# Query rows of a decoder layer: SBUF to SBUF in nine transfers instead of a round trip through DRAM

### Which function is being tuned?

```python
x = _layernorm(x + _L0_attn_ref(x, ...))
x = _layernorm(x + _L0_xattn_ref(ctx_2048, x, L0_xattn_b, itok_Bx1_68_817))
x = _layernorm(x + _L0_ffn_ref(x, ...))

def _L0_xattn_ref(memory, query, b, seq_len):   # UNITS = 128, NUM_HEADS = 16, dh = 8
    k_mem, v_mem = jnp.split(memory, 2, axis=2)
    Q = _split_heads(query, NUM_HEADS) * dh ** (-0.5)
    Kh = _split_heads(k_mem, NUM_HEADS)
    Vh = _split_heads(v_mem, NUM_HEADS)
    logits = jnp.einsum('bhqd,bhkd->bhqk', Q, Kh) + b
    logits = logits + MASK_VALUE * (1.0 - valid)[:, None, None, :]
    weights = jax.nn.softmax(logits, axis=-1)
    out = jnp.einsum('bhqk,bhkd->bhqd', weights, Vh)
```

### What does the change do?

`queries` writes QP straight from QT. For each of the nine pairs (i, j) one transfer takes part i, 128 rows of 256 columns (64 KB in pieces of 512 bytes), to the 8 partitions of QP from 8 x (3i + j) on. The DRAM tensor q_rows, its semaphores and the wait of SyncE between the two legs are gone. All nine are behind the wait for the buffer of QP, the next group's QT waits until all nine have landed, and TensorE counts nine of them.

```diff
-        q_rows = dram("q_rows", [NG, PARTS, PARTS, XH * H, GP], BF16)
...
-        q_out = [sem(f"q_out{g}") for g in range(NG)]
...
             def queries(g):
 
                 sp.wait_ge(s["qt_done"], g + 1)
-                for j in range(PARTS):
-                    sp.dma_start(q_rows[g].rearrange("i j r q -> j r i q")[j], QT[:, :, :]).then_inc(q_out[g], 16)
-                sp.wait_ge(q_out[g], 16 * PARTS)
                 if g >= 2:
                     sp.wait_ge(s["st_full"], UG * (g - 1))
-                sp.dma_start(QP[0:KROWS, g % 2, :, :],
-                             q_rows[g].rearrange("i j (d h) q -> (i j d) h q", h=H)).then_inc(q_in[g], 16)
+                for i in range(PARTS):
+                    for j in range(PARTS):
+                        r = (PARTS * i + j) * XH
+                        sp.dma_start(QP[r:r + XH, g % 2, :, :], QT[:, i, :]).then_inc(q_in[g], 16)
...
                     elif kind == "qt":
                         act.wait_ge(s["qt_full"], i + 1)
                         if i:
-                            act.wait_ge(q_out[i - 1], 16 * PARTS)
+                            act.wait_ge(q_in[i - 1], 16 * PARTS * PARTS)
...
                 if x % UG == 0:
                     pe.wait_ge(k_in[grp], 16 * (1 + GB))
-                    pe.wait_ge(q_in[grp], 16)
+                    pe.wait_ge(q_in[grp], 16 * PARTS * PARTS)
```

### What did one profiled run look like?

How to read it: one execution, slowest core, us unless ns; L and a number is a source line. 1 busy time by engine, 2 the same in 40 slices (tenths; PEclk the granted TensorE clock), 3 DMA queues, 4 the chain that set the end, 5 groups by cost and what they waited for, 6 DMA issues and landing times. The chain is left out here.

```text
span 307.2 us, 6304 instructions
## 1 busy us (share of the span) xinstructions
PE 257.7 (84%) x2146; PEld 231.8 (75%) x2146; DVE 206.6 (67%) x518; ACT 176.6 (57%) x547; POOL 135.2 (44%) x202
## 2 busy tenths in 40 slices
PE   7877999949769999779978399679988997898891
PEld 6565888938658778668857388579978996898791
DVE  6857756755708787547875246877897869877762
ACT  2466777655714759747768446447647774453451
POOL 4115443484803145406538325346655673531322
PEclk9999999998977999979999869969999999999998
DMA  6970105260294010500005300044000000000000
GB/s 173 245 199 1 20 9 157 79 149 0 80 246 133 25 37 4 148 9 0 4 0 148 91 1 5 0 107 130 2 5 4 19 0 2 6 14 2 15 4 17
DMA packets 24999, 17.58 MB, mean 57 GB/s; under 512 B 4286, under 2 KB 24008, under 8 KB 24392
## 3 DMA queue, kind: packets, MB, share of 16 engines
q1 hardware_dynamic: 23352, 16.66, 20.9%
q10 hardware_dynamic: 1616, 0.53, 0.8%
HBM read 11.69 MB, written 5.25 MB: 55 GB/s over the span
## 5 line engine op out<-in xcount | busy, mean ns | idle before, releaser
L501 POOL TENSOR_TENSOR EX<-EX,RCP 128x512 f32<-128x512 f32 x32 | 33.6, 1050 | 93.3 <-DVE RCP L960 93.3
L626 ACT ACTIVATE EX<-bank,NMX 128x128 f32<-128x128 f32 x128 | 45.3, 371 | 9.5 <-DVE NMX L835 9.4
L584 ACT ACTIVATE Th<-bank 128x512 fp32r<-128x512 f32 x32 | 19.2, 599 | 39.2 <-PE bank L1022 39.0
L1236 PE MATMUL bank<-WD,HT 128*128 128x128 f32 x256 | 35.5, 282 | 2.3 <-ACT WY L612 2.3
L1218 PE MATMUL bank<-VP,PTs 128*128 128x128 f32 x256 | 37.4, 293 | 0.0
L1218 PEld LDWEIGHTS bank<-VP,PTs 128*128 128x128 f32 x256 | 34.0, 207 | 0.0
L1236 PEld LDWEIGHTS bank<-WD,HT 128*128 128x128 f32 x256 | 31.8, 195 | 2.6 <-issue 1.7
L854 DVE SCALAR_TENSOR_TENSOR SG<-SG,bank 128x512 f32<-128x512 f32 x32 | 21.8, 682 | 16.4 <-ACT SG L619 16.4
L828 DVE TENSOR_REDUCE NMX<-bank 128x4 f32<-128x512 f32 x32 | 21.7, 683 | 16.0 <-PE bank L1108 16.0
L612 ACT ACTIVATE WY<-bank,WT 128x128 f32<-128x128 f32 x64 | 20.1, 370 | 20.9 <-PE bank L1236 15.4
L495 POOL TENSOR_TENSOR Z<-WY,Z 128x256 f32<-128x256 f32 x28 | 22.3, 796 | 16.2 <-ACT WY L612 15.9
(11 more groups left out here) (177 smaller groups left out, 759.4 us busy)
## 6 DMA issues: line engine op xcount, KB each, us to landing
k_rows<-KT SPq DMA_DIRECT2D x12, 192.0 KB, 2.4
KP<-k_rows SPq DMA_DIRECT2D x4, 576.0 KB
q_rows<-QT SPq DMA_DIRECT2D x12, 192.0 KB, 2.5
QP<-q_rows SPq DMA_DIRECT2D x4, 576.0 KB
GUD<-in_L_ffn_gate_w SPq DMA_DIRECT2D x4, 256.0 KB, 5.3
GUD<-in_L_ffn_up_w SPq DMA_DIRECT2D x4, 256.0 KB, 5.7
GUD<-in_L_ffn_down_w SPq DMA_DIRECT2D x4, 256.0 KB, 3.1
WV<-in_L_attn_Wv SPq DMA_DIRECT2D x1, 512.0 KB, 9.9
```

The lines of the kernel that those rows point to most:

```text
L501: g.tensor_tensor(e, e, RCP[:, n % 4, :, None].broadcast_to([P, HU, P]), ALU.mult).then_inc(s["p_norm"], 1)
L626: ins = a.activation(EX[:, n % 3, j * P:(j + 1) * P], bank[S_BANK[n % 2]][:, j * P:(j + 1) * P], ACT.Exp, bias=NMX[:, n % 4, j:j + 1], acc ...
L1236: ins = mm(bank[Y_BANK][:, h2 * D:(h2 + 1) * D], HT[:, f % 2, i, h2 * P:(h2 + 1) * P], WD[:, e, i, :], start=i == 0, stop=i == 1)
```

### How long did it take before?

| | before |
|---|---|
| time, median of 3 (lowest to highest) | 312.03 us (308.28 to 312.52) |
| profiled execution, its time and its span | 310.16 us, 307.2 us |
| TensorE matmul busy | 257.7 us (84%) |
| VectorE busy | 206.6 us (67%) |
| ScalarE busy | 176.6 us (57%) |
| GpSimd busy | 135.2 us (44%) |
| q_rows <- QT | 12 issues of 192 KB, 2.5 us to landing |
| QP <- q_rows | 4 issues of 576 KB |
| DMA queue 1 | 23352 packets, 16.66 MB, 20.9% of 16 engines' span |

### What was expected?

TensorE was taken to bound the stage, stopping for query rows in groups 1 and 2. Gains of 2.5 + 3.3 + 2.5, less some 1.5 for other waits, made 6.8 us: 305.2 us, range 300.5 to 310.5.

### Did it help?

Change in run time: +1.6%.

| | before | after |
|---|---|---|
| time, median of 20 runs | 311.31 us | 316.3 us |
| ratio to before, 95% interval | | 1.0165 (1.0129 to 1.0202) |
| profiled execution, time and span | 310.16 us, 307.2 us | 312.66 us, 309.8 us |
| DMA queue 1 | 16.66 MB, 20.9% | 14.30 MB, 20.7% |

The round trip is gone: the queue moves 2.36 MB less (16.66 - 14.30), and yet the DMA engines are as busy as before, 20.7% against 20.9%.

What follows compares the result with a forecast made beforehand.

Steps and rivals of the forecast that it cites:

- What bounds the stage: Cross scores opening groups 1 and 2: TensorE, full until then, stands still for the query rows, 3.61 and 4.91 us.
- The issues: SyncE's query transfers: nine issues of 64 KB at 0.49 us each, 4.4 us, replace three.
- The landing: Query writes in group 1: the last lands 2.0 us behind the last issue, making 6.4 us against 8.9.
- the gain of 2.5 us in group 1: First query issue to scores in group 1: 6.4 us forecast against 8.9 before.
- Group 0: SyncE held 4.4 us instead of 3.8 before the third keys, but less traffic beside them: -0.5 to +1 us.
- Group 2 and the clock: Group 2 takes 7 us against 10.3, gaining 3.3; shorter stops in groups 1 and 2 keep the clock, gaining 2.5.
- The strongest way to the other side: Small transfers issue at about 1.0 us each, third keys leave 5 us later, about 318 us; slower given 0.08.

### Why was the prediction wrong?

The kernel works the batch in four groups, 0 to 3. The main cause of the 1.65% is the shape of the destination. Each of the nine transfers writes 64 KB into 8 adjacent partitions of SBUF, and these take it slowly: nine such transfers by themselves took 11.6 us, nine to 8 partitions nine apart took 7.5 us, and the old way through DRAM took 8.7 us. With the destinations nine apart, and the same long issues, the whole kernel took 303.96 us, 1 to 2% below the kernel before; as the change has them it took 316.3 us, 1.65% above it. That gain is not the new order of the rows: with the order alone changed and the queries still through DRAM, the kernel was 1.5% slower than before. The Trainium skill, in "SBUF — State Buffer", section "Door 1: The DMA port swizzle", says that the rate depends on how many of 16 SBUF ports the partitions reach, four neighbours sharing one, at about 27 GB/s each. By that section of the Trainium skill a transfer to 8 adjacent rows reaches two ports, 54 GB/s as an estimate, and one to 8 rows nine apart reaches eight. The trace bears it out roughly: the nine transfers to adjacent rows ran at 66 GB/s, somewhat above the estimate.

- **What bounds the stage: right.** The prediction said that TensorE is full up to the first cross scores of groups 1 and 2 and then stands still for the query rows. Where the rows came later (group 1, 10.6 us after the first issue instead of 8.9) the stop grew, from 3.61 to 5.26 us. Where they came sooner (group 2, 9.0 instead of 10.3) it shrank, from 4.91 to 2.03 us.
- **The issues: mis-sized.** Nine issues were put at 0.49 us each, 4.4 us in all, from the old transfers to DRAM. They take 0.67 each, 6.0 us. Nine transfers of the same size measured by themselves took 4.1 us to issue toward DRAM in 128 rows, and 5.6 to 6.0 toward SBUF or toward 8 x 16 rows of DRAM. The old rows were no measure for the new shape.
- **The landing: the step that failed.** The prediction let the last transfer land 2.0 us behind the last issue, as the old writes to DRAM did. It was 137.49 - 132.90 = 4.6 us in group 1, counted to the first scores, since the same 0.60 MB moved at 66 GB/s and not at 193. With the destinations nine apart the assumption holds (132.12 - 130.42 = 1.7 us). Together the two terms make 10.6 us where 6.4 were forecast, so the gain of 2.5 us in group 1 became a loss of 1.7. With the direct way in group 1 alone the kernel was 1.5% slower (0.7 to 2.3) by the ratio and 0.5% by the medians.
- **Group 0: wrong sign.** No score waits for the query rows here, but behind them SyncE sends the third set of keys, which ScalarE and then TensorE wait for. The prediction counted -0.5 to +1 us of gain, because there would be "less traffic beside them". There are fewer bytes, but they hold the DMA engines longer. The third keys queue behind them and land 12.7 us after the first query issue instead of 10.6, and TensorE stops 2.1 us more. With the same long issues and the destinations nine apart the keys landed after 9.9 us, so it was the data and not the issues.
- **Group 2 and the clock: mechanism right, size off.** First issue to scores was put at 7 us and was 9.0, a gain of 1.3 and not of 3.3. Of the miss, 1.6 us is the issues. The landing took 3.0 us (179.62 - 176.65), less than in group 1, and with the destinations nine apart the way from first issue to scores was hardly shorter, 8.6 us. Why adjacent partitions cost less here stays open. But the stop fell by 2.9 us and the clock held: 1.00 from 174 to 182 us, where it had been 0.57. From the first scores of group 2 to the queries of group 3 it then took 27.5 us instead of 30.1. In group 1, where the stop grew, the clock was at 0.50 over 136 to 140 us; from its scores to the queries of group 2 it took 33.2 us instead of 33.0, so that cost little.
- **The strongest way to the other side** named slower issues, of 1.0 us, and 318 us. The time came near it. The issues were slower than forecast, 0.67 us each, but the kernel with equally long issues and spread destinations was faster than the one before. So the loss came from the slow data, which the prediction had no price for.

The bill of the two profiled executions, from one mark to the next: 0.7 us ahead of the first query transfers, where the kernels are alike; group 0 +2.1, and +0.6 from its scores to the next queries; group 1 +1.7 and +0.2; group 2 -1.3 and -2.7; the rest of the kernel +1.3, where the granted clock over 205 to 210 us was 0.55 instead of 0.97. That is +2.6 us of span. The medians lie 5.0 us apart, and which part the profiled pair shows too small isn't settled. The direct way in group 0 alone cost 0.8%, with an interval (-0.1% to 1.7%) that includes no loss at all. How the 1.65% divides between groups 0 and 1 is not shown.

### What carries over to other kernels?

Price a DMA by the partitions that it writes, and not by its bytes alone or by whether it touches DRAM: nine transfers of 64 KB, each into 8 neighbouring partitions, took 11.6 us, and a round trip of the same rows through DRAM 8.7. If a layout is free, choose the order of the rows so that each transfer is spread over the partitions, but look at what the other reads of that layout lose. And a slow transfer that nothing waits for still delays what is queued behind it: here the third keys, by 2.1 us.

### What did the hardware show beyond that?

- Nine issues of 64 KB take 4.1 us toward DRAM in 128 rows, but 5.6 to 6.0 us toward SBUF, in 8 or in 128 partitions, or toward DRAM in 8 x 16 rows. In all of these sets but the one to 8 adjacent partitions, the issue is the limit and the DMA engines idle between transfers.
- Sets of transfers to 8 rows nine apart show peaks of 0.5 in the busy share of the DMA engines, those of 128 rows 0.9. The Trainium skill, in "DMA: Bandwidth & Descriptors", section "Why a DMA increments its semaphore by 16 and not by 1", says that the number of engines is the largest up to 16 that divides the outer dimension of both sides; the trace agrees in these peaks. The set to 8 adjacent rows reaches 0.7, so the busy share is no count of engines, and no run here counts them.
- Reading the key and query rows back in the order feature, then pair, which makes the outer dimension of the DRAM side 8 instead of 72, made the kernel through DRAM 1.5% slower (0.95% to 2.0%), at the same bytes; the read-back of the queries in group 2 then took 5.9 us instead of 5.1, and its issue 0.69 instead of 0.33. By the same rule of the Trainium skill this goes from 12 engines to 8. No run here takes that apart from the longer issue.
